# Mixing expert weights by 32-row array blocks, in two rounds, with the z products ahead

### What is the reference?

```python
# x: (128, 32, 128) = 4096 tokens of 128 features; cond_8: (128, 8), one row y for each sequence b
x = x + fp8_gemm(lora_base(x, cond_8))                     # layer 0
masked_w = weight * mask[None, :, :]                       # weight (8, 128, 128): g, o, t
w_bot = einsum('bg,got->bot', y, masked_w)                 # the mixing: one 128x128 matrix for each b
z = einsum('bnt,bot->bno', x, w_bot) + bias
hn = layernorm(z);  q, k, v = hn @ wq, hn @ wk, hn @ wv
o = softmax(q k^T / sqrt(8)) v                             # 16 heads of 8, within the 32 tokens of b
x2 = z + o @ wo + bo;  hn2 = layernorm(x2)
out = x2 + expert[argmax(hn2 @ gate_w)](hn2)               # 8 experts, 128 -> 512 -> 128
out = x + out
```

### What was edited?

The 128 rows are taken as four blocks of 32 rows. Each block r holds four of the 16 values of o, so its streamed operand has 4 x 16 = 64 columns, and `ybd` shrinks to a quarter. A product uses the 32 rows of one block of the array; blocks 2k and 2k+1 take turns and write to banks 1 and 2. There are 2 rounds of 16 products (each recorded as two), in place of 4 pairs. Two evictions (512 elements in each partition, as before) follow each round, and both of the second round stand ahead of the normalisation on ScalarE. The products of z come ahead of the first round.

```diff
-MIX_BANK = (1, 2, 1, 3)
...
-    [("mask_o", 16), ("y_rep", B), ("mix_w", G * H), ("mix_mask", G * H)],
+    [("mask_o", 4), ("y_rep", B), ("mix_w", G * H), ("mix_mask", G * H)],
...
-        ybd = sb("ybd", [P, 16, CB])
+        ybd = sb("ybd", [P, 4, CB])
...
             def mix(a, k):
-                for u in range(2):
-                    blk = 2 * k + u
-                    mm = pe.matmul(dn[MIX_BANK[k]][:, u * 256:(u + 1) * 256], col["mix_w"][:, blk * P:(blk + 1) * P],
-                                   ybd[:, :, :].rearrange("p o b -> p (o b)"), start=True, stop=True)
+                for blk in range(8):
+                    for r in (2 * k, 2 * k + 1):
+                        f = slice(32 * r, 32 * r + 32)
+                        mm = pe.matmul(dn[1 + r % 2][:, blk * 64:(blk + 1) * 64], col["mix_w"][f, blk * P:(blk + 1) * P],
+                                       ybd[f, :, :].rearrange("p o b -> p (o b)"), start=True, stop=True,
+                                       tile_position=(32 * r, 0))
                 mm.then_inc(sem["wb_mm"], 1)
...
-                if a is not None:
-                    wait(pe, "ybd", a + 1)
-                    wait(pe, "wb_out", 4 * a)
-                    if m is not None:
-                        wait(pe, "o_t", m + 1)
-                    pe.wait_ge(sem["mix_masked"], 1)
-                    mix(a, 0)
                 if n is not None:
...
+                if a is not None:
+                    wait(pe, "ybd", a + 1)
+                    wait(pe, "wb_out", 4 * a)
+                    if m is not None:
+                        wait(pe, "o_t", m + 1)
+                    wait(pe, "u_out", a + 1)
+                    pe.wait_ge(sem["mix_masked"], 1)
+                    mix(a, 0)
                 if j is not None:
                     scores(range(2, 3))
...
                 if a is not None:
-                    wait(pe, "u_out", a + 1)
+                    wait(pe, "wb_out", 4 * a + 2)
                     mix(a, 1)
-                    wait(pe, "wb_out", 4 * a + 1)
-                    mix(a, 2)
-                    if m is not None:
-                        wait(pe, "hn2_t", m + 1)
-                    elif n is not None:
-                        wait(pe, "v_out", n)
-                    else:
-                        pe.wait_ge(sem["setup2"], 5)
-                    mix(a, 3)
...
-                    wait(pe, "wb_out", 4 * a + 2 if a is not None else 4 * NC)
+                    wait(pe, "wb_out", 4 * a + 4 if a is not None else 4 * NC)
...
-            def mix_out(a, k):
-                wait(act, "wb_mm", 4 * a + k + 1)
+            def mix_out(a, r):
+                wait(act, "wb_mm", 2 * a + r // 2 + 1)
                 wait(act, "z_mm", a)
-                act.activation(wb[:, :, 32 * k:32 * k + 32].rearrange("p b (u o) -> p b u o", u=2),
-                               dn[MIX_BANK[k]][:, :].rearrange("p (u o b) -> p b u o", u=2, o=16),
+                act.activation(wb[:, :, :].rearrange("p b (u r o) -> p b u r o", u=8, r=4)[:, :, :, r, :],
+                               dn[1 + r % 2][:, :].rearrange("p (u o b) -> p b u o", u=8, o=4),
                                ACT.Copy).then_inc(sem["wb_out"], 1)
...
                 if a is not None:
                     mix_out(a, 0)
+                    mix_out(a, 1)
...
                 if a is not None:
-                    mix_out(a, 1)
+                    mix_out(a, 2)
+                    mix_out(a, 3)
                 if n is not None:
...
-                if a is not None:
-                    mix_out(a, 2)
-                    mix_out(a, 3)
...
                     pool.tensor_tensor(ybd[:, :, :],
-                                       col["y_rep"][:, bass.ds(a * CB, CB)].unsqueeze(1).to_broadcast([P, 16, CB]),
-                                       col["mask_o"].unsqueeze(2).to_broadcast([P, 16, CB]),
+                                       col["y_rep"][:, bass.ds(a * CB, CB)].unsqueeze(1).to_broadcast([P, 4, CB]),
+                                       col["mask_o"].unsqueeze(2).to_broadcast([P, 4, CB]),
                                        ALU.mult).then_inc(sem["ybd"], 1)
...
-        "mask_o": (p[:, None] // G == np.arange(16)),
+        "mask_o": (p[:, None] // G % 4 == np.arange(4)),
```

More of the change, by code:

```diff
@@ L823, in iteration @@
                     wait(pe, "q8", 2 * (a + 1))
-                    wait(pe, "wb_out", 4 * a + 2)
+                    wait(pe, "wb_out", 4 * a + 4)
                     if n is not None:
@@ L1240, in iteration @@
                 if a is not None:
-                    wait(pool, "wb_mm", 4 * a)
+                    wait(pool, "wb_mm", 2 * a)
                     hold(pool, "held_pool")
                     pool.tensor_tensor(ybd[:, :, :],
-                                       col["y_rep"][:, bass.ds(a * CB, CB)].unsqueeze(1).to_broadcast([P, 16, CB]),
-                                       col["mask_o"].unsqueeze(2).to_broadcast([P, 16, CB]),
+                                       col["y_rep"][:, bass.ds(a * CB, CB)].unsqueeze(1).to_broadcast([P, 4, CB]),
+                                       col["mask_o"].unsqueeze(2).to_broadcast([P, 4, CB]),
                                        ALU.mult).then_inc(sem["ybd"], 1)
```

### What did one profiled run look like?

The page is one execution under the profiler, slowest core; times in us unless marked ns, Lnnn a source line. Parts: engine busy times, 40 slices in busy tenths (PEclk is TensorE's granted clock), DMA queues, the critical chain, the costliest instruction groups (busy, mean ns, idle before and its releaser), DMA issues.

```text
span 360.3 us, 10457 instructions
## 1 busy us (share of the span) xinstructions
PE 281.5 (78%) x3542; PEld 211.8 (59%) x3549; DVE 206.4 (57%) x546; ACT 192.3 (53%) x414; POOL 208.9 (58%) x294
## 2 busy tenths in 40 slices
PE   3585878987879897889887895777897668999860
PEld 1343455665565675656656553566886557978850
DVE  1525186789788888897887955576255122322220
ACT  1265567587568577566774652422753325555430
POOL 1343145365866774876666457273777565557671
PEclk9999898989998989989988566557999999999995
DMA  7024000100200100201001001263376877687720
GB/s 245 35 53 209 6 28 2 32 2 2 90 2 32 58 0 29 73 0 58 4 3 60 0 5 58 57 189 126 114 227 188 229 224 213 181 229 209 232 73 1
DMA packets 17369, 32.22 MB, mean 89 GB/s; under 512 B 3100, under 2 KB 9248, under 8 KB 17072
## 3 DMA queue, kind: packets, MB, share of 16 engines
q1 hardware_dynamic: 13968, 24.85, 23.8%
q0 software_dynamic: 2784, 6.32, 4.9%
q10 hardware_dynamic: 576, 0.53, 0.4%
HBM read 24.18 MB, written 7.95 MB: 89 GB/s over the span
## 4 chain that ended last, share of the span: by engine, by line
PE 31%; issue 17%; POOL 15%; DVE 14%; DMA 12%; ACT 7%; SPq 2%; POOLq 1%; DVEq 0%; ACTq 0%
DMA out<-ob,id_u 8%; POOL routed L1308 5%; PE d L644 4%; PE so L654 4%; DVE pt L1076 3%; POOL rs L1233 3%; ACT kx L882 3%; PE d L388 2%; PE d L376 2%; PE so L666 2%; PE d L676 2%; PE d L800 2%; DMA rin<-routed 2%; PE so L376 2%; DMA routed<-pad 1%
## 5 line engine op out<-in xcount | busy, mean ns | idle before, releaser
L1308 POOL DMA_INDIRECT routed<-rows,slot x32 | 32.0, 1000 | 29.2 <-issue 20.4
L582 POOL DMA_INDIRECT out<-ob,id_u x39 | 39.0, 999 | 12.2 <-issue 7.6
L644 PE MATMUL d<-ybd,pack_sb 128*128 128x256 f32 x128 | 37.9, 448 | 2.6 <-POOL ybd L1244 1.9
L644 PEld LDWEIGHTS d<-ybd,pack_sb 128*128 128x128 f32 x128 | 27.8, 225 | 14.6 <-issue 7.3
L872 ACT ACTIVATE pr<-pr 128x512 f32<-128x512 f32 x32 | 19.8, 623 | 29.2 <-DVE pr L1062 29.2
L654 PE MATMUL so<-kx,qt 32*32 32x128 f32 x1024 | 34.2, 300 | 0.0
L1273 POOL TENSOR_TENSOR t<-pr 128x1024 f32<-128x1024 f32 x8 | 19.0, 2381 | 22.3 <-ACT pr L872 22.3
L654 PEld LDWEIGHTS so<-kx,qt 32*32 32x32 f32 x1024 | 26.2, 115 | 5.8 <-issue 4.3
L573 POOL TENSOR_TENSOR res<-rin,w1s 128x128 f32<-128x128 f32 x39 | 17.8, 456 | 19.6 <-DMA out<-ob,id_u 15.9
L376 PE MATMUL d<-xt,w1s 128*128 128x128 f32 x160 | 24.2, 297 | 5.5 <-DMA w1s<-w 1.9
L882 ACT ACTIVATE kx<-d,bk_mask,pack_sb 128x512 f32<-128x512 f32 x32 | 23.1, 777 | 5.9 <-PE d L800 5.9
(11 more groups left out here) (170 smaller groups left out, 659.1 us busy)
## 6 DMA issues: line engine op xcount, KB each, us to landing
w1s<-w SPq DMA_DIRECT2D x39, 322.0 KB, 3.6
rin<-routed SPq DMA_DIRECT2D x39, 128.5 KB, 3.0
xb<-x_t SPq DMA_DIRECT2D x8, 256.0 KB, 3.1
pack_sb<-pack SPq DMA_DIRECT2D x1, 2048.0 KB, 8.3
pack_sb<-pack SPq DMA_DIRECT2D x1, 1096.0 KB, 5.9
routed<-pad SPq DMA_DIRECT2D x5, 128.5 KB, 4.0
out<-ob,id_u POOLq DMA_INDIRECT x39, 3.0
pack_sb<-pack SPq DMA_DIRECT2D x1, 566.5 KB, 7.1
```

Source lines behind the costliest of these rows:

```text
L582: pool.indirect_dma_start(out, bass.IndirectOffsetOnAxis(id_u[u][:, 0:1], 0), ob[u][:, :], None, bounds_check=N_TOK - 1, oob_is_err=False) ...
L644: mm = pe.matmul(dn[MIX_BANK[k]][:, u * 256:(u + 1) * 256], col["mix_w"][:, blk * P:(blk + 1) * P], ybd[:, :, :].rearrange("p o b -> p (o ...
L1308: pool.indirect_dma_start(routed, bass.IndirectOffsetOnAxis(slot[:, g:g + 1], 0), rows[:, g, :], None).then_inc(sem["scattered"], 16)
```

### What were the times without the change?

| | before |
|---|---|
| median of 3 runs | 364.57 us (360.82 to 366.54) |
| the profiled execution's own time | 362.56 us |
| its span in the trace | 360.3 us |
| PE busy | 281.5 us (78%) |
| PEld busy | 211.8 us (59%) |
| DVE busy | 206.4 us (57%) |
| ACT busy | 192.3 us (53%) |
| POOL busy | 208.9 us (58%) |
| chain that ended last, by engine | PE 31%, issue 17%, POOL 15%, DVE 14%, DMA 12%, ACT 7% |

### Faster or slower?

Change in run time: +6.8%.

The changed kernel takes 388.5 us (median of 10 runs, 384.72 to 390.57) against 364.31 us for the kernel before (10 runs, 359.8 to 366.86): ratio 1.0684, with a 95% interval of 1.062 to 1.0748. It is slower by 6.8%. The profiled execution took 388.52 us by its own time and 386.6 us as a span. Some executions of a kernel take a per cent or more longer at a lower clock: the medians in this text count them, the ratios leave them out.

What follows compares the result with a forecast made beforehand. The prediction took the path to change hands among VectorE, GpSimd's scatter and TensorE, so mixing only partly sets the end. Gains less ScalarE's delay net about 0.3 us in each of eight iterations, 2 to 3 us less: 362.5 us, likely 357 to 369.5.

Steps and rivals of the forecast that it cites:

- Row blocks overlap, so 32 products with their loads take 60 ns each, 3.8 us an iteration.: Mixing on TensorE: two overlapped 119 ns weight loads give 60 ns a product, 64 products 3.8 us an iteration.
- TensorE gains 0.3 to 2 us an iteration.: Mixing on TensorE: 3.8 us an iteration against about 4.1, or more at halved clock, gaining 0.3 to 2 us.
- the row that it named: Profile row of the kernel before, 8 mixing products in 1.99 us, cited for about 4.1 us at full clock.
- Little of what happens on TensorE reaches the end, since VectorE holds the path.: Steady loop: little gain reaches the end; VectorE waits 0.68 us for gate products, elsewhere TensorE waits 1.31 us for transposed probabilities.
- ScalarE evicts both last banks before it normalises, 0 to 0.4 us later each iteration.: ScalarE at the second round's end: evicting both banks first can bring the transposed hn 0 to 0.4 us later.
- the operand from GpSimd: Mixing's smaller operand on GpSimd, 0.62 us before, may give 0.4 us where the scatter is late.
- The strongest rival, 374 us if the loads didn't overlap: Mixing loads don't overlap: 7.6 us, values 1.2 us later in eight iterations, about 374 us; chance of slower 0.16.

### Why was the prediction wrong?

The main cause: TensorE's clock. The change makes the products of the mixing use 32 of the array's 128 rows for 64 columns behind each load of 128 weight columns. TensorE then stood at 1.2 GHz for about 169 us of the span instead of 76 us, and what it does behind the first round of an iteration took up to twice as long: the second round 3.68 us in place of 2.00, the gate products 1.88 us in place of 0.95, the same scores 1.93 us in place of 1.08. In the same new order, with whole-array products of 256 columns put back alone, the kernel took 368.6 us at a mean clock of 0.861, and the changed one 388.5 us at 0.782. That is 20 of the 24 us lost (18 if each is set against the kernel before in its own batch, by the ratios 1.0684 and 1.0178). About 6 of the 20 us belong to one iteration in which TensorE paused for 3.39 us without a wait that the profile shows and then went on at half clock; it took 34.0 us, its neighbours 28.2 us. Eight kernels were traced: all four in which the instruction queue moved 35 packets have such a pause (3.4 to 3.6 us), and none of the four with 24 to 26 packets has one. That leaves some 14 of the 20 us for the clock (an estimate, 20 - 6), the greater part. What makes the pause was not isolated.

The number of rows alone was tested with products that didn't overlap: with 32 rows 426.3 us at 0.752, with all 128 rows (the rest of the operand zeros, and neighbours taking turns between banks) 411.8 us at 0.857, though a round there took 3.79 us rather than 3.36 at full clock. Both have the pause, so it is not what parts them.

Step by step, each step of the prediction in short:

- "Row blocks overlap, so 32 products with their loads take 60 ns each, 3.8 us an iteration." Right. A round of 32 took 2.00 us, 62 ns a product, 4.0 us an iteration at 2.4 GHz; with neighbours in the same block a round took 3.36 us. The Trainium skill ("TensorE: Matmul & The Clock Gate", Part 3) says that a weight load overlaps products in flight only where the row group differs; 2.00 against 3.36 us agrees. Its section on LDWEIGHTS says that a load of 32 rows by 128 columns takes as long as one of 128 by 128; the shortest took 181 ns here and 186 ns before, which agrees.
- "TensorE gains 0.3 to 2 us an iteration." This is the step that failed. Against 4.0 us stood 1.03 + 2.86 = 3.9 us of the kernel before where its clock was up, so nothing was gained even at 2.4 GHz; the forecast put 4.1 us there, but the row that it named (8 products in 1.99 us) gives 3.98. And the sum took the clock of the kernel before as given, 0.93 in the steady part. It was 0.75 after, half of the rounds took longer than 2.00 us, up to 3.68, and an iteration grew from 24.4 to 27.4 us. The forecast read the halved clock in the mixing of before as something that the change could only relieve. It also had no term for any effect of 48 more recorded products and loads an iteration on the issue of instructions, where the pause lies.
- "Little of what happens on TensorE reaches the end, since VectorE holds the path." True only while TensorE is fast. Its share of the chain that ended last went from 31% to 49%, and VectorE waited 1.57 us for the gate products where it had waited 0.68 us.
- "ScalarE evicts both last banks before it normalises, 0 to 0.4 us later each iteration." Borne out as far as it can be seen: with the new order alone (whole-array products) an iteration took 24.8 us, from 27.68 to 201.51 us for seven, against 24.4; all of the order cost 4 us by the medians and 6 us by the ratios (1 to 12), its lower clock (0.90 against 0.93 there) included. TensorE waited four times, 3.3 us in all, for the operand from GpSimd in the kernel before, and never in the new order, with the operand of 0.29 us or with that of 0.62 us; it didn't make up for the rest.
- The strongest rival, 374 us if the loads didn't overlap, named another mechanism. When it was made real, by ordering the products block by block, it cost 426.3 us, as the clock came on top of the longer rounds.

Ahead of the first z the same cause is joined by a wait. The first iteration has nothing to fill the gap between the rounds. In the changed kernel the first round began at 16.06 us and took 3.67 us, the second waited for the evictions, began at 20.91 us and took 3.68 us. Then TensorE stood for 1.61 us without a wait that the profile shows. Before, all the mixing of that chunk ran from 15.59 us in 4.89 us. The first z began 4.9 us later; in the new order with whole-array products 1.7 us later.

The other way round was tested too. With 21 us of whole-array products added to the changed kernel, its mean clock was 0.848 and its time 391.3 us, 2.8 us more. It lacks the pause, so that total says less than its iterations do: four in a row took 27.2 us each, against 28.2 us for those beside the pause in the changed kernel, which have less work. And with two blocks of 64 rows and 128 columns a product a round took only 1.16 us, yet the time was 369.9 us at 0.839, no better than the 368.6 us of whole-array products in that order.

What stays open: how the clock is decided from this, and what makes the pause. The runs vary rows alone only in products that don't overlap, and change rows and columns together in the others, so the cost isn't split between the two. Why the new order by itself takes the clock from 0.93 to 0.90 in the steady part wasn't isolated either.

### What carries over to other kernels?

Cutting a product into row blocks makes TensorE's work thinner as well as shorter; price it at both clock levels, and look at the granted clock after every such change before looking at waits. Where the change adds instructions, compare the instruction queue's packets too, and look for one iteration that is longer than its neighbours. Where products of the whole array keep the clock up for everything behind them, exchanging them for small ones pays only if much time is saved at the full clock, and here it was none (4.0 against 3.9 us). The durations of untouched work, here the scores at 1.08 or 1.93 us, are a quick test of whether a clock or a wait is at fault.

### What did the runs show of the hardware that was not expected?

- A busy TensorE can sit at 1.2 GHz. In the steady part of the changed kernel it was busy 81.89 of 90 us at a mean granted clock of 0.75; before, 74.17 of 87 us at 0.93. The Trainium skill ("TensorE: Matmul & The Clock Gate", Part 1) says that the gate is set by how busy the engine has been. The profile's busy time isn't that measure here: the clock fell near 142.8 us although TensorE had been busy for all of the 4.00 us ahead of it. (That the busy share is higher in the changed kernel is partly the lower clock itself.)
- Rows of zeros count. The 128-row products at a clock of 0.87 (five iterations behind the first z) read zeros in 96 of their 128 operand rows, so the non-zero arithmetic was that of the 32-row products at 0.71.
- More work can make an iteration shorter: with 2.6 us of whole-array products added to each, iterations took 27.2 us in place of 28.2 us. (In all, 21.0 us busy were added for 2.8 us, without the pause of the changed kernel.)
- TensorE can pause for 3.4 to 3.6 us inside the pipeline without a wait that the profile shows. Four kernels whose instruction queue moved 35 packets did, four with 24 to 26 packets did not. The number of instructions alone doesn't decide it: the kernel with the most of them, 11340, moved 26 packets and had no pause.
- At 2.4 GHz a product of 64 columns with its load of 128 weight columns took 62 ns where neighbours used different row blocks, 105 ns (3.36 us by 32) in the same block of 32 rows, and 118 ns (3.79 us by 32) over all 128 rows.
- An eviction that wrote runs of 4 contiguous elements took as long as one with runs of 32: 587 ns against 582, on average.
